# A three-layer graph attention kernel: the last block's 53 rows stored as 128 into padded tables, its output and residual moved as 48 and 5 rows

### Which function is being tuned?

```python
def _gat(x, src, dst, W, a_src, a_dst, b, concat):
    h = (x @ W).reshape(n, h_, c_)
    e = (h * a_src).sum(-1)[src] + (h * a_dst).sum(-1)[dst]
    e = jnp.where(e > 0, e, 0.2 * e)
    m = jax.ops.segment_max(e, dst, num_segments=n)
    w = jnp.exp(e - m[dst])
    alpha = w / (jax.ops.segment_sum(w, dst, num_segments=n)[dst] + 1e-16)
    out = jax.ops.segment_sum(h[src] * alpha[:, :, None], dst, num_segments=n)
    out = out.reshape(n, h_ * c_) if concat else out.mean(axis=1)
    return out + b

h = elu(_gat(x, src, dst, W1, as1, ad1, b1, True)  + x @ s1W + s1b)   # 128 -> 4 heads x 64
h = elu(_gat(h, src, dst, W2, as2, ad2, b2, True)  + h @ s2W + s2b)   # 256 -> 4 heads x 64
h = elu(_gat(h, src, dst, W3, as3, ad3, b3, False) + h @ s3W + s3b)   # 256 -> 6 heads x 128, mean
return layernorm(x + h)                                               # no gain, no bias
```

### Which lines change?

The tables of layers 1 and 2 get 3200 rows instead of 3125 (`NP` is 25 x 128). `store_row` always stores all 128 partitions of `rowb`; rows 3125 to 3199 receive what the buffer held from an earlier block, and no index points to them. The output store and the residual load of the last block are issued as two DMAs, one of 48 rows and one of 5; the counts of the waits follow.

```diff
+def node_parts(i):
+
+    n = nodes(i)
+    return ((0, n),) if n % 16 == 0 else ((0, n - n % 16), (n - n % 16, n))
...
-    feats = [dram(f"feats{l.number}", (N, l.ROW)) for l in DENSE]
+    feats = [dram(f"feats{l.number}", (NP if l.number else N, l.ROW)) for l in DENSE]
...
-                sp.dma_start(feats[l.number + 1][i * NODES:i * NODES + nodes(i), :], rowb[B % 2][0:nodes(i), 0:nxt.ROW]).then_inc(lsem(f"row_stored{B % 2}"), 16)
+                sp.dma_start(feats[l.number + 1][i * NODES:(i + 1) * NODES, :], rowb[B % 2][:, 0:nxt.ROW]).then_inc(lsem(f"row_stored{B % 2}"), 16)
...
-                sp.dma_start(out[i * NODES:i * NODES + nodes(i), :], yb[i % 2][0:nodes(i), :]).then_inc(lsem(f"out{i % 2}"), 16)
+                for r0, r1 in node_parts(i):
+                    sp.dma_start(out[i * NODES + r0:i * NODES + r1, :], yb[i % 2][r0:r1, :]).then_inc(lsem(f"out{i % 2}"), 16)
...
-                sp.dma_start(x0[i % 2][0:nodes(i), :], x[i * NODES:i * NODES + nodes(i), :]).then_inc(lsem(f"residual{i % 2}"), 16)
+                for r0, r1 in node_parts(i):
+                    sp.dma_start(x0[i % 2][r0:r1, :], x[i * NODES + r0:i * NODES + r1, :]).then_inc(lsem(f"residual{i % 2}"), 16)
...
-        sp.wait_ge(lsem("out0"), 16 * 13)
+        sp.wait_ge(lsem("out0"), 16 * 14)
...
-                v.wait_ge(lsem(f"residual{i % 2}"), 16 * (i // 2 + 1))
+                v.wait_ge(lsem(f"residual{i % 2}"), 16 * (i // 2 + len(node_parts(i))))
```

### What did one profiled run look like?

One profiled execution on the slowest core, in us unless ns is written; L12 is line 12 of the kernel. 1 busy time (PEld: TensorE's weight loads), 2 busy tenths in 40 slices (PEclk: granted clock), 3 DMA queues, 4 the chain that ended last, 5 costly groups with the idle time before them and its releaser, 6 DMA issues.

```text
span 1772.0 us, 26649 instructions
## 1 busy us (share of the span) xinstructions
PE 1250.9 (71%) x8446; PEld 1204.0 (68%) x8446; DVE 913.1 (52%) x2592; ACT 382.7 (22%) x1124; POOL 1216.5 (69%) x1263
## 2 busy tenths in 40 slices
PE   5465776777677627787877777882777777787786
PEld 4355666666566526777777777771777777777786
DVE  4454555454555424554544455542566666666664
ACT  2011111111111201221211111220233333333333
POOL 0677777777777267777777777707777777777770
PEclk9987666665766658988889888885889888888889
DMA  3622333333333134454444444414444444444440
GB/s 91 176 64 75 76 77 76 79 79 75 77 77 77 37 101 116 131 131 131 131 128 129 128 129 130 125 39 116 128 133 132 135 131 132 130 133 132 133 119 10
DMA packets 115239, 188.22 MB, mean 106 GB/s; under 512 B 24832, under 2 KB 80050, under 8 KB 115092
## 3 DMA queue, kind: packets, MB, share of 16 engines
q0 software_dynamic: 53248, 139.38, 30.2%
q1 hardware_dynamic: 60539, 45.46, 8.5%
q10 hardware_dynamic: 1305, 1.59, 0.3%
HBM read 175.38 MB, written 10.98 MB: 105 GB/s over the span
## 4 chain that ended last, share of the span: by engine, by line
PE 37%; POOL 24%; DVE 14%; DMA 12%; issue 10%; ACT 1%; SPq 1%; DVEq 1%; POOLq 0%; ACTq 0%
POOL mem L1637 24%; PE ps L1891 23%; DMA mem<-feats,mem 10%; PE ps L1854 2%; DVE mem L2160 2%; PE ps L1913 2%; PE ps L1934 2%; PE ps L1871 2%; DVE mem L2153 2%; PE ps L1863 1%; DVE mem L2155 1%; DVE mem L2142 1%; DVE mem L2124 1%; DVE mem L2140 1%; DVE mem L2128 1%
## 5 line engine op out<-in xcount | busy, mean ns | idle before, releaser
L1637 POOL DMA_INDIRECT mem<-feats,mem x1248 | 1213.8, 973 | 510.2 <-issue 327.5
L1891 PE MATMUL ps<-mem 128*128 128x128 f32 x4900 | 811.6, 329 | 2.0 <-DVE mem L2182 0.6
L1891 PEld LDWEIGHTS ps<-mem 128*128 128x128 f32 x4900 | 751.4, 239 | 5.3 <-issue 0.8
L1715 ACT ACTIVATE mem<-ps 128x160 f32 (+4 forms) x735 | 226.1, 308 | 1001.9 <-PE ps L1891 980.5
L1871 PE MATMUL ps<-mem 128*80 128x48 f32 (+2 forms) x150 | 38.1, 351 | 404.9 <-DVE mem L2131 404.9
L1871 PEld LDWEIGHTS ps<-mem 128*80 128x80 f32 (+2 forms) x150 | 26.6, 234 | 420.0 <-DVE mem L2131 420.0
L2124 DVE TENSOR_TENSOR mem<-mem,ps 128x80 f32<-128x80 f32 (+6 forms) x99 | 20.5, 226 | 340.6 <-DMA mem<-feats,mem 333.6
L2172 DVE TENSOR_TENSOR mem<-mem,ps 128x420 f32<-128x420 f32 (+1 forms) x294 | 181.1, 659 | 9.9 <-PE ps L1880 9.0
L2182 DVE TENSOR_TENSOR mem<-mem,ps 128x4 f32 (+2 forms) x660 | 110.5, 167 | 116.4 <-ACT mem L1715 82.4
L1913 PEld LDWEIGHTS ps<-mem 128*128 128x128 f32 (+1 forms) x1200 | 153.2, 201 | 4.4
L1913 PE MATMUL ps<-mem 128*128 128x64 f32 (+3 forms) x1200 | 151.8, 283 | 0.0
(11 more groups left out here) (141 smaller groups left out, 983.1 us busy)
## 6 DMA issues: line engine op xcount, KB each, us to landing
mem<-feats,mem POOLq DMA_INDIRECT x1248
mem<-dloc_d SPq DMA_DIRECT2D x300, 52.5 KB
mem<-mask_d SPq DMA_DIRECT2D x48, 140.6 KB
mem<-mask_d SPq DMA_DIRECT2D x24, 210.9 KB
feats<-mem SPq DMA_DIRECT2D x24, 131.0 KB
feats<-mem SPq DMA_DIRECT2D x24, 130.0 KB
feats<-mem SPq DMA_DIRECT2D x5, 322.3 KB
mem<-in_x SPq DMA_DIRECT2D x24, 64.0 KB
```

The lines of the kernel that those rows point to most:

```text
L1637: pool.indirect_dma_start(out=rows_of(l, B, t, t + 1)[:, 0, :], out_offset=None, in_=feats[l.number], in_offset=bass.IndirectOffsetOnAxis( ...
L1715: nc.scalar.activation(o.rearrange("p (d h) w -> p d h w", h=l.H), i_, ACT.Copy).then_inc(lsem("evacuated"), 1)
L1891: last = nc.tensor.matmul(z[:, d * ZW:(d + 1) * ZW], lhsT=rows_of(l, B, 2 * p + k, 2 * p + k + 1)[:, 0, d * P:(d + 1) * P], rhs=wide_weigh ...
```

### What were the times without the change?

| what | value |
|---|---|
| time, median of 3 runs | 1774.04 us |
| time of the profiled execution | 1773.72 us |
| its span in the profile | 1772.0 us |
| busy: TensorE / VectorE / ScalarE / GpSimd | 1250.9 / 913.1 / 382.7 / 1216.5 us |
| chain of waits: TensorE / GpSimd / VectorE / DMA / issue | 37 / 24 / 14 / 12 / 10 % |
| chain of waits, line 1637 (gathers on GpSimd) | 24 % |
| chain of waits, DMA of the gathers | 10 % |
| one gather on GpSimd, median of 1248 | 946 ns |
| issue of a row store on SyncE (line 1584), median of 50 | 324 ns |
| issue of an output store on SyncE (line 1587), median of 25 | 349 ns |
| issue of a residual load on SyncE (line 1594), median of 25 | 490 ns |

### What did the forecast say?

GpSimd's gathers set the pace inside layers; at two boundaries and the end everything waits for one 53-row transfer. Gains of 5.4 and 0.8 us sum to 6.2, less a little: 1768.2 us, range 1766.0 to 1771.5.

### Faster or slower?

New time over old: 0.9982, so close to no change.

| | before | after |
|---|---|---|
| median time, 20 runs each | 1774.30 us | 1770.54 us |
| ratio | | 0.9982, 95% interval 0.9974 to 0.9990 |
| profiled execution: time / span | 1773.72 / 1772.0 us | 1772.38 / 1770.5 us |
| first gather starts | 52.30 us | 55.50 us |
| boundary 0 to 1, last scores done to next gather | 5.34 us | 2.03 us |

The kernel is 0.18% faster: 3.2 us, interval 1.8 to 4.6. Here is the chain of waits of the kernel after at the two boundaries (start us, us, what); it answers to the earlier trace rows.

The account below looks back on a forecast made before the run.

Parts of the forecast that it names:

- its time passes to the end in full: At both layer boundaries: GpSimd, on the path from there on, passes the gain to the end, 5.4 us for two.
- the trickle of 6 to 25 GB/s: Last 53-row store at a layer boundary: about 18 KB in 1.25 us, 3.8 us for its 53.8 KB, like one DMA engine.
- the boundary term: At each of two layer boundaries: 128 rows transfer in 0.75 us, giving back 2 to 3 us, say 2.7.
- The bit taken off for gathers that start while the small `dloc_d` loads run: After the boundaries: a little, given no size of its own, taken off the 6.2 us sum, leading to 1768.2 us.
- The end: Output store: 53 rows taking 1.28 us should take some 0.15 us as 48 and 5, second issue about 0.35; gain 0.8 us.
- The sum of 6.2 us: Whole kernel: 5.4 us from two boundaries and 0.8 us at the end; the residual's second load costs nothing.
- the strongest way to a slower result: Gathers land later from moved tables: 0.15 us more in some 48 waits, about 1775 us; slower by over 0.2% had 0.04.
- The 0.80 for faster by over 0.2%: Whole kernel: chance 0.80 of faster by over 0.2%, beside 0.16 for within 0.2% and 0.04 for slower.

Follow-up runs that it names:

- the store part alone: Against the kernel before: tables of 3200 rows and the 128-row store, output and residual as before; 1767.69 us, ratio 0.9981 (0.9971 to 0.9992).

### Why was the prediction right on the boundaries and missed half of the time?

The kernel went from 1774.30 to 1770.54 us, 0.18% or 3.2 us by the ratio (1.8 to 4.6). The main cause of the gain is the last row store of layers 0 and 1. Before, its 53 rows kept the chain of waits for 5.08 and 5.09 us; as 128 rows they keep it for 1.77 and 1.87 us. The main cause of what is missing is the larger tables: with the tables of 3200 rows alone and the stores as before, the kernel was 3.5 us slower (1.4 to 5.5), and most of that stands in the preparation. It goes with the place that the tensors get in HBM more than with the tables' size, for a layout that put the edge lists back gave 8.9 us (5.5 to 12.2) with the same tables. What in the place does it stays open.

- **What bounds the kernel there.** The prediction said that nothing else runs at a boundary and that its time passes to the end in full. That was right: with 8.6 us put into the two boundaries by one more store of the 53 rows at each, the kernel took 9.0 us more (6.7 to 11.3), and with 6.8 us taken out by storing 48 and 5 rows into tables of 3125 rows it took 6.6 us less (4.6 to 8.7).
- **Why 53 rows are slow.** The prediction read the trickle of 6 to 25 GB/s as one DMA engine where the 128-row store has many. The traces bear it out: as 128 rows the same block moves at 237 and 287 GB/s in 0.5 us, and as 48 and 5 rows it peaks at 133 GB/s. The Trainium skill (DMA: Bandwidth & Descriptors, section Why a DMA increments its semaphore by 16 and not by 1) says that a DMA is spread over the largest number of engines up to 16 that divides the slowest dimension on both of its sides, which makes 1 engine of 53 rows, 16 of 48 or 128, and 5 of 5. The trace agrees: 13 to 26 GB/s in the slices of the 53 output rows before the change and up to 358 GB/s in those of a 128-row store, and beside the rows 1 short packet for the 53 output rows and 21 for the 48 and 5, as many as 1 engine and 16 + 5 would leave with one each.
- **The size of the boundary term.** 2.7 us were forecast for each boundary; 3.3 and 3.2 were measured from the last scores to the next gather. The rate of the 53-row store was read well, but the gain was put too low, at 2 to 3 us. The bit taken off for gathers that start while the small `dloc_d` loads run was not needed: the first gathers still follow each other at 1.25 us.
- **The end.** 0.8 us were forecast for the output as 48 and 5 rows; the profile shows 0.9 (2.93 to 2.02 us). In the time it can't be told: the store part alone gave 0.9981 and the whole change 0.9982.
- **The step that failed.** The sum of 6.2 us had no term for the tables' growth. The move of the tables in HBM did appear, as the strongest way to a slower result, but with its price on the gathers, 0.15 us in each of some 48 waits (the chain before holds 64 of them). In layer 1 the gathers did not change: with the tables alone the mean wait was 2.77 us and before 2.76, and the layer took 563.9 and 563.8 us. In layer 2 the waits were longer, 3.66 against 3.47 us, but the layer took only 0.7 us more. Most of the price fell on the preparation, 2.6 of the 3.4 us between the two profiles. There the chain waits for the padded edge list to be written to HBM and read back: 10.1 to 10.5 and 3.0 to 3.5 us in the profiles of three kernels with tables of 3125 rows, 12.3 to 12.5 and 3.6 to 4.0 us in three with 3200, and 52.3 to 52.8 against 54.9 to 55.5 us to the first gather. It is not the small copies alone: from 16 to 21 us all transfers together moved 51 to 53 GB/s in those three and 110 to 122 in the others. With the edge lists put back to their old place, the third table moved behind them and the rest of the change kept, the kernel was 8.9 us faster than before (5.5 to 12.2), with 53.6 us to the first gather. The mirror test, which only pushed the edge lists and the tensors behind them away in the kernel before, made it 1.8 us slower (0.0 to 3.6), too wide to fix the share of each tensor.
- **The account.** 3.3 + 3.2 + 0.9 of gain less 3.5 for the tables is 3.9 us; measured are 3.2 (1.8 to 4.6). The forecast of 1768.2 us stood 2.3 us below the measured 1770.54, which lies near the upper end of the range of 1766.0 to 1771.5. That it lies inside is in part luck: the two boundaries gave 1.1 us more than forecast, which made up for a third of a loss that had no term. The 0.80 for faster by over 0.2% was too sure, since the gain is 0.18% (0.10 to 0.26).

### What carries over to other kernels?

Where an engine waits for one transfer of an odd number of rows, as the 53 here, try to split it into a part that is a multiple of 16 and a rest, and leave the tensor's size as it is; here that took 6.6 us off (4.6 to 8.7), while the 128-row stores into padded tables took off 3.4 (1.4 to 5.1). Resizing a tensor in HBM can move the tensors behind it, so compare the stretches that the change does not touch; whether declaring the resized ones last is enough was not tried by itself. Read the stretches ahead of the change too: most of the loss stood in the first 56 us of the profile, and the change acts at 620.

### What did the runs show of the hardware?

The time of the same transfers went with the layout of the tensors in HBM: 24.5 KB written as four pieces took the chain 10.1 to 10.5 us in three kernels with tables of 3125 rows and 12.3 to 12.5 us in three with 3200. In the same stretch, from 16 to 21 us, all transfers of the core moved 110 to 122 and 51 to 53 GB/s, the input loads too, whose source the change does not resize. What in the layout does it was not tried, and each kernel has one profile.

Storing 48 and 5 rows by two issues was no slower than one of 128: 1.94 and 2.42 us from the release to the next gather at the two boundaries, against 2.03 and 2.61 us.

Single profiles scatter more than the effect sought: layer 0, from its first gather to the release of its last store, took 569.8 us before, 566.7 after, 569.8 with the tables alone and 562.1 with the store part alone, though none of them changes its gathers or its work on the blocks. Only the repeated runs could settle 3 us.
